# A two-layer interaction network: the step order of TensorE and ScalarE rearranged

**Profile.** How to read it: one execution, slowest core, us unless ns; L and a number is a source line. 1 busy time by engine, 2 the same in 40 slices (tenths; PEclk the granted TensorE clock), 3 DMA queues, 4 the chain that set the end, 5 groups by cost and what they waited for, 6 DMA issues and landing times. The chain is left out here.

```text
span 2817.3 us, 86706 instructions
## 1 busy us (share of the span) xinstructions
PE 2566.9 (91%) x32220; PEld 1884.6 (67%) x32220; DVE 2114.9 (75%) x1564; ACT 1814.9 (64%) x4246; POOL 1948.7 (69%) x1489
## 2 busy tenths in 40 slices
PE   0499999999999999999999999999999999993689
PEld 0367777777777767766767777667777777761587
DVE  2488898888888888887888888878888888872100
ACT  0277777777777777776777777767777777772001
POOL 6799877777989866677989767678998677640000
PEclk9899999999999999999999999999999999996799
DMA  4867766766677666666677666666776667668770
GB/s 121 118 157 167 176 167 163 169 170 168 157 174 172 164 161 174 165 159 163 166 163 173 158 165 171 161 157 168 167 165 172 170 159 170 169 166 145 144 135 0
DMA packets 888063, 444.41 MB, mean 158 GB/s; under 512 B 601940, under 2 KB 884644, under 8 KB 886357
## 3 DMA queue, kind: packets, MB, share of 16 engines
q1 hardware_dynamic: 881077, 435.33, 64.3%
q0 software_dynamic: 6560, 3.39, 1.3%
HBM read 242.74 MB, written 206.65 MB: 160 GB/s over the span
## 5 line engine op out<-in xcount | busy, mean ns | idle before, releaser
L620 DVE TENSOR_TENSOR ex<-ex,ps_r 128x2000 f32<-128x2000 f32 x512 | 1114.9, 2219 | 216.6 <-ACT ps_r L698 214.0
L678 ACT ACTIVATE ex<-ps_phi 128x400 f32<-128x400 f32 x2560 | 1134.0, 519 | 104.1 <-PE ps_phi L795 103.4
L795 PE MATMUL ps_phi<-t_rows,reused 128*128 128x200 bf16 x5120 | 649.1, 255 | 68.9 <-ACT ex L678 43.7
L858 PE MATMUL ps_o<-reused,xt 128*128 128x200 f32 x3328 | 674.2, 342 | 0.0
L806 PE MATMUL ps_z<-ex,zsel 128*32 128x200 f32 x10240 | 646.9, 342 | 0.2 <-ACT ex L678 0.2
L507 POOL TENSOR_TENSOR reused<-reused 128x1600 f32<-128x1600 f32 x128 | 464.7, 3630 | 250.1 <-DVE reused L650 249.2
L795 PEld LDWEIGHTS ps_phi<-t_rows,reused 128*128 128x128 bf16 x5120 | 455.1, 122 | 269.6 <-ACT ex L678 172.9
L858 PEld LDWEIGHTS ps_o<-reused,xt 128*128 128x128 f32 x3328 | 554.1, 193 | 2.2
L687 ACT COPY xt<-ps_phi 128x384 f32<-128x384 f32 (+2 forms) x512 | 246.5, 481 | 284.2 <-PE ps_phi L848 281.9
L824 PE MATMUL ps_s<-ex,vst 128*32 128x200 f32 x8192 | 403.2, 338 | 25.3 <-DVE ex L620 24.8
L848 PE MATMUL ps_phi<-ident,reused 128*128 128x128 f32 (+1 forms) x1664 | 292.9, 290 | 128.6 <-POOL reused L507 116.6
(11 more groups left out here) (71 smaller groups left out, 1745.0 us busy)
## 6 DMA issues: line engine op xcount, KB each, us to landing
scr_r<-rz SPq DMA_DIRECT2D x128, 800.0 KB, 4.5
r_rows<-scr_r SPq DMA_DIRECT2D x256, 400.0 KB
t_rows<-scr_t SPq DMA_DIRECT2D x128, 400.0 KB, 4.2
reused<-scr_d SPq DMA_DIRECT2D x512, 80.0 KB
scr_t<-t_split SPq DMA_DIRECT2D x256, 150.0 KB
scr_s<-s_st SPq DMA_DIRECT2D x512, 50.2 KB
scr_t<-t_split SPq DMA_DIRECT2D x128, 100.0 KB
scr_d<-in_blank SPq DMA_DIRECT2D x2, 5280.0 KB, 23.5
```

What stands on the lines that cost most here:

```text
L620: nc.vector.tensor_tensor(e, e, ps_r[qh][:, 0:2 * G].unsqueeze(1).to_broadcast([P, FG, 2 * G]), ALU.mult).then_inc(norm_done, 1)
L678: nc.scalar.activation(ex[par][:, j, 2 * qh:2 * qh + 2, :].rearrange("p q g -> p (q g)"), slot("p", p)[:, 0:2 * G], ACT.Exp).then_inc(ex_r ...
L795: mm = nc.tensor.matmul(slot("p", p)[:, i * G:i * G + G], a_diag[par][:, q * KH + kh, fg:KL * F:FG], t_rows[par][:, q * KH + kh, :], start ...
L858: mm = nc.tensor.matmul(ps_o[:, 0:J], xt[:, g, i * P:i * P + P], cw0_sb[:, ct, :], start=(ct == 0), stop=(ct == CT - 1))
```

**Old kernel.**

| | before |
|---|---|
| time, median of 3 runs (lowest to highest) | 2799.69 us (2798.38 to 2805.77) |
| the profiled execution: its time, its span | 2819.37 us, 2817.3 us |
| mean granted TensorE clock | 0.976 of full |
| PE busy | 2566.9 us, 91% |
| DVE, POOL, ACT busy | 2114.9 us (75%), 1948.7 us (69%), 1814.9 us (64%) |
| exponential of one pair of logits, L678, ACT | 2560 of 519 ns |
| copy of a transposed group, L687, ACT | 512 of 481 ns |
| multiply by the reciprocals, L620, DVE | 512 of 2219 ns |
| first product and subtraction of layer 0, L462 and L467, POOL | 128 each, 2902 and 2894 ns |
| last product of layer 0, L507, POOL | 128 of 3630 ns, 250.1 us idle before |

**Task.**

```python
def _cin(inputs, params):              # inputs: (512, 40, 32)
    res = inputs
    outs = []
    for wq, wk, wv, cw in params:      # layer 0: 40 rows in res, layer 1: 200
        x0_wk = inputs * wk
        x0_wv = inputs * wv
        xi_wq = res * wq
        phi = jnp.einsum('bfk,bgk->bkfg', x0_wk, xi_wq)
        alpha = jax.nn.softmax(phi, axis=2)
        x = alpha * jnp.transpose(x0_wv, (0, 2, 1))[:, :, :, None]
        x = x.reshape(Bb, Kk, -1)
        out = jnp.einsum('bkc,cj->bjk', x, cw[0])   # 200 columns j
        outs.append(out)
        res = out
    return jnp.concatenate(outs, axis=1).sum(axis=-1)
...
h = jnp.concatenate([z, dense_ctx], axis=1)
h = jnp.maximum(h @ W_top1 + b_top1, 0.0)
h = jnp.maximum(h @ W_top2 + b_top2, 0.0)
y = h @ W_top3
```

**Change tried.** No instruction's operands and no amount of work change, only the order within a tick on PE and ACT, with the PSUM rotation `ORDER` and its waits following it. A wait of `turn` on the copy of the group before is dropped, and `free` looks back through the rotation for the last user that exists. On PE, `sum_k(k, 1)` and `sum_k_last` move to earlier rounds; `layer1(l, 0)`, `layer1(l, 1)` and `layer1(l, 2)` stand one by one in the second half; `sum_k(m, 0)` moves behind `sum_f` 9. On ACT, the copy of `out0` moves from behind two exponentials to behind five, and the copies `turned`, `spread`, `s_st` and `z0_st` take new places.

```diff
--- before.py
+++ after.py
@@ -67,8 +67,8 @@
 DD = 16
 ZC = [(0, 0, P), (1, P, J - P)]
 ROT = 3
-ORDER = ([("x", 0), ("p", 0), ("p", 1), ("x", 1), ("p", 2), ("p", 3), ("x", 2), ("p", 4), ("p", 5), ("x", 3)]
-         + [("p", i) for i in range(6, NPAIR)])
+ORDER = [("x", 0), ("p", 0), ("p", 1), ("p", 2), ("x", 1), ("p", 3), ("p", 4), ("p", 5), ("p", 6), ("x", 2), ("p", 7), ("p", 8),
+         ("p", 9), ("p", 10), ("p", 11), ("x", 3), ("p", 12), ("p", 13), ("p", 14), ("p", 15), ("p", 16), ("p", 17), ("p", 18), ("p", 19)]
 VW = 40
 ZW = J // Q
 SOUT = 16 * Q
@@ -702,34 +702,40 @@
                 if on(c, l):
                     turned(0)
                 if on(c, n):
-                    exps(0, 1)
+                    exps(0, 1, 2)
+                if on(c, l):
+                    turned(1)
+                if on(c, n):
+                    exps(3, 4)
                 if on(c, o):
                     act.wait_ge(main_done, after(c, o, TG, TG))
                     act.wait_ge(z0_ps, after(c, o, 1, 0))
                     nc.scalar.copy(out0[:], ps_o[:, 0:J]).then_inc(out0_ready, 1)
-                if on(c, l):
-                    turned(1)
-                if on(c, n):
-                    exps(2, 3)
-
-                if on(c, l):
-                    turned(2)
-                if on(c, n):
-                    exps(4, 5)
+                if on(c, n):
+                    exps(5)
                 if on(c, a):
                     act.wait_ge(logit_seq, after(c, a, 2, 2))
                     x = prob[1 - par][:].rearrange("p g f -> p (g f)")
                     nc.scalar.activation(x, x, ACT.Exp).then_inc(l0_exp, 1)
-
+                if on(c, n):
+                    exps(6)
                 if on(c, l):
-                    turned(3)
-                if on(c, n):
-                    exps(6, 7)
-
+                    turned(2)
+                if on(c, n):
+                    exps(7, 8, 9, 10)
                 if on(c, k):
                     act.wait_ge(s_ps, after(c, k, KH, KH))
                     act.wait_ge(s_out, after(c, k, SOUT, 0))
                     nc.scalar.copy(s_st[:, :, 0:G], ps_s[:, 0:2 * G].rearrange("p (r g) -> p r g", r=2)).then_inc(s_sb, 1)
+                if on(c, n):
+                    exps(11)
+                if on(c, l):
+                    turned(3)
+                if on(c, m):
+                    spread(m, 0)
+                    spread(m, 1)
+                if on(c, n):
+                    exps(12, 13, 14, 15, 16, 17)
                 if on(c, o):
                     act.wait_ge(z0_ps, after(c, o, 1, 1))
                     if isinstance(o, int) and o % SEG == 0 and not early(c, o, 2 * SEG):
@@ -737,21 +743,10 @@
                         act.wait_ge(z0_out, chunks(chunk_of(c, o), 2 * 16 * Q, (o % STEPS // SEG - 1) * 16 * Q))
                     ho, so = half_of(o, h)
                     nc.scalar.copy(z0_st[:, ho, so].rearrange("p o j -> p (o j)"), ps_s[:, 2 * G:2 * G + ZW]).then_inc(z0_sb, 1)
-                if on(c, n):
-                    exps(8, 9, 10)
-                if on(c, m):
-                    spread(m, 0)
-                    spread(m, 1)
-
-                if on(c, n):
-                    exps(11, 12, 13)
-
-                    exps(14, 15, 16)
                 if on(c, m):
                     spread(m, 2)
-
-                if on(c, n):
-                    exps(17, 18, 19)
+                if on(c, n):
+                    exps(18, 19)
                 if on(c, m):
                     spread(m, 3)
 
@@ -769,16 +764,15 @@
 
                 def free(kind, i):
 
-                    at_ = ORDER.index((kind, i))
-                    was, w = ORDER[(at_ - ROT) % len(ORDER)]
-                    if was == "x":
-                        if on(c, l):
-                            pe.wait_ge(xt_sb, after(c, l, TG, w + 1))
-                    elif at_ >= ROT:
-                        if on(c, n):
-                            pe.wait_ge(ex_ready, after(c, n, NPAIR, w + 1))
-                    elif on(c, n) and not early(c, n, 1):
-                        pe.wait_ge(ex_ready, after(c, n, NPAIR, w + 1 - NPAIR))
+                    for at_ in range(ORDER.index((kind, i)) - ROT, -2 * len(ORDER), -ROT):
+                        was, w = ORDER[at_ % len(ORDER)]
+                        back = -(at_ // len(ORDER))
+                        if was == "x" and on(c, l - back):
+                            pe.wait_ge(xt_sb, after(c, l, TG, w + 1 - TG * back))
+                            return
+                        if was == "p" and on(c, n - back):
+                            pe.wait_ge(ex_ready, after(c, n, NPAIR, w + 1 - NPAIR * back))
+                            return
 
                 def logits(*pairs):
 
@@ -840,7 +834,6 @@
 
                     if g == 0:
                         pe.wait_ge(x_ready, after(c, l, 1, 1))
-                    pe.wait_ge(xt_sb, after(c, l, TG, g))
                     free("x", g)
                     x = prob[par][:].rearrange("p g f -> p (g f)")
                     for i, ct in enumerate(XGS[g]):
@@ -874,57 +867,74 @@
                     logits(0, 1)
                 if on(c, o):
                     layer1(o, 3)
+                if on(c, n):
+                    logits(2)
                 if on(c, l):
                     turn(1)
                 if on(c, n):
-                    logits(2, 3)
+                    logits(3)
+
+                if on(c, n):
                     sum_f(n, ex[par], 0)
 
+                if on(c, n):
+                    logits(4, 5)
+
+                if on(c, k):
+                    sum_k(k, par, 1, range(Q))
+
+                if on(c, n):
+                    logits(6)
                 if on(c, l):
                     turn(2)
                 if on(c, n):
-                    logits(4, 5)
+                    logits(7)
+
+                if on(c, k):
+                    sum_k_last(k, par)
+                if on(c, n):
                     sum_f(n, ex[par], 1)
 
+                if on(c, n):
+                    logits(8, 9, 10)
+
+                if on(c, n):
+                    sum_f(n, ex[par], 2)
+                    sum_f(n, ex[par], 3)
+
+                if on(c, n):
+                    logits(11)
                 if on(c, l):
                     turn(3)
-                if on(c, n):
-                    logits(6, 7)
+                    layer1(l, 0)
+                if on(c, n):
+                    logits(12, 13, 14)
                 if on(c, l):
-                    layer1(l, 0)
-                if on(c, n):
-                    sum_f(n, ex[par], 2)
-                if on(c, k):
-                    sum_k(k, par, 1, range(Q))
+                    layer1(l, 1)
+                if on(c, n):
+                    logits(15, 16)
+
+                if on(c, n):
+                    sum_f(n, ex[par], 4)
                 if on(c, o):
                     sum_out0()
-                if on(c, k):
-                    sum_k_last(k, par)
-
-                if on(c, n):
-                    logits(8, 9, 10)
-                if on(c, l):
-                    layer1(l, 1)
-                if on(c, n):
-                    sum_f(n, ex[par], 3)
-
-                    logits(11, 12, 13)
+                if on(c, n):
+                    sum_f(n, ex[par], 5)
+
+                if on(c, n):
+                    logits(17)
                 if on(c, l):
                     layer1(l, 2)
                 if on(c, n):
-                    sum_f(n, ex[par], 4)
-
-                    logits(14, 15, 16)
-                    sum_f(n, ex[par], 5)
+                    logits(18, 19)
+
+                if on(c, n):
                     sum_f(n, ex[par], 6)
-
-                    logits(17, 18, 19)
                     sum_f(n, ex[par], 7)
+                    sum_f(n, ex[par], 8)
+                    sum_f(n, ex[par], 9)
                 if on(c, m):
                     sum_k(m, 1 - par, 0, range(Q))
-                if on(c, n):
-                    sum_f(n, ex[par], 8)
-                    sum_f(n, ex[par], 9)
 
             pipeline(pe, tick)
```

More of the change, by code:

```diff
@@ L885, in tick @@
                 if on(c, n):
-                    logits(4, 5)
-                    sum_f(n, ex[par], 1)
-                if on(c, l):
-                    turn(3)
-                if on(c, n):
-                    logits(6, 7)
-                if on(c, l):
-                    layer1(l, 0)
-                if on(c, n):
-                    sum_f(n, ex[par], 2)
-                if on(c, k):
-                    sum_k(k, par, 1, range(Q))
-                if on(c, o):
-                    sum_out0()
+                    logits(7)
                 if on(c, k):
@@ L904, in tick @@
                 if on(c, n):
+                    sum_f(n, ex[par], 1)
+                if on(c, n):
                     logits(8, 9, 10)
+                if on(c, n):
[3 more added lines that the diff above has]
+                    logits(11)
```

(16 more changed lines are left out.)

**After the run.** The kernel now needs 1.6% less time.

The kernel after takes 2755.59 us (median of 4 runs, 2753.9 to 2759.45) against 2802.72 us for the kernel before in the same comparison (2798.38 to 2805.77): 47 us less, a ratio of 0.9835 with a 95% interval of 0.9814 to 0.9855. The profiled execution of the kernel before lay 17 us above its median, so the two spans, 2817.3 and 2757.5 us, differ by more, 59.8 us. What follows of steps and waits is read from these two profiled executions.

What follows compares the result with a forecast made beforehand. ScalarE was taken to pace the first half of a step, GpSimd the steps with gathers; 72 steps gaining 0.5 us make 36 us, and 2799.7 less 34 gives 2766 us, with 8 chances in 10 for 2722 to 2812 us.

Steps and rivals of the forecast that it cites:

- the short rounds of the first half: First half of a step: ScalarE needs 1.5 us per old round, TensorE about 1.3 us; weighted sums move into these rounds.
- ScalarE paces the rounds of the first half, and filling them is the gain: First half of a step: logits' weight loads wait about 1 us a step for exponentials; weighted sums put there add no work.
- The last sums ahead of the last weighted sum let the reciprocal start earlier, if VectorE is through by then: End of step: denominators' last sums precede the 1.56 us weighted sum; earlier reciprocal if VectorE's multiplies are done; no gain priced.
- Steps without gathers gain 0.5 us, 36 us in all: Steps without gathers, 18 of 32 and 72 in all: each gains 0.5 us, together 36 us.
- Steps with gathers gain hardly anything, since GpSimd is full in them: Steps with gathers, 14 of 32 and 56 in all: GpSimd is almost always busy, so they stay near 19.3 us.
- The way to a slower kernel, out0 and t_rows late and the large exponential in the way: Layer 0: out0 about 0.7 us later, large exponential blocks short rounds; 0.3 us lost per step gives 2838 us; slower: 0.17.

Runs made afterwards that it cites:

- second execution: The kernel after, unchanged, run and profiled again in a later comparison: 2768.69 us, ratio 0.9797 to the kernel before.

**Why the prediction was right, and where its reasons were not.**

The time forecast was 2766 us and the time measured 2755.59 us, down by 47 us where 34 were forecast. The forecast added up a gain of 0.5 us in each step without gathers (72 of them, 36 us, written as 34 in the last subtraction) and hardly anything in the others. These two terms are borne out in kind. The place that the forecast gave for the gain, the first half of a step, is not, so that the closeness of the number is in part luck: 0.5 us was estimated for a place that brought nothing.

**The main cause.** It is the order of the second half of a step together with its end, not the short rounds of the first half. With the first half left as before and only the second half and the end rearranged, the kernel had a ratio of 0.9815 to the kernel before; the whole change had 0.9797 beside it. Two things came together there, and the starts of the matmuls in the kept traces tell them apart. For each pair of neighbours on TensorE (what kind of matmul follows what kind) the 10th percentile of the time from start to start, over all eight traces, is taken as the time that the pair takes undisturbed. Added up over the order of a kernel, that gives what its order alone costs; the rest is waiting, and a granted clock a little under full. It is an estimate; with the 2nd to the 50th percentile instead, the difference between the two orders stays at 0.19 to 0.21 us. Means of 100 steps (21st to 121st reciprocal), us per step:

| kernel | order alone | rest | step |
|---|---|---|---|
| before | 17.29 | 1.78 | 19.07 |
| before, the last weighted sum moved behind the last denominators | 17.29 | 1.83 | 19.12 |
| after, that one move undone | 17.09 | 1.83 | 18.92 |
| second half and end as after, first half as before | 17.08 | 1.64 | 18.72 |
| after, two profiled executions | 17.08 | 1.47 and 1.60 | 18.56 and 18.69 |
| before, without the later gathers | 17.29 | 1.62 | 18.91 |
| after, without the later gathers | 17.08 | 1.16 | 18.25 |

*Neighbours, 0.21 us a step.* In the old order denominators stood three times a step right behind first-layer matmuls, with 0.262 us from start to start. In the new order logits stand there, with 0.169 us, and the denominators follow logits or each other. That alone is 0.28 us less; other pairs give 0.07 us back. Over 126 intervals 0.21 us are 26 us, of the 60 us by which the first two profiled executions differ.

*Waits, 0.31 us a step (0.18 in the second execution).* In the old order ScalarE stood still about 2 us a step (202.3 us in 2000) until the last weighted sum of an older step was through; 1.5 us of first-layer matmuls, among others, stood ahead of that sum on TensorE. Its later exponentials and its copies of the reciprocals came behind it: VectorE waited 128.2 us for those copies, and the weighted sums' weight loads 38.3 us for VectorE's multiplies. With the second half and the end rearranged these three waits fell to 46.6, 29.6 and nothing, and in the whole change to nothing, 11.6 and 3.6 us. That the first of them brought on the others is argued from this order of events; no run moved the first-layer group alone.

**The end of the step needs the rest, and the rest needs it.** The last weighted sum moved behind the last denominators in the old kernel, and nothing else, made it 0.3% slower (ratio 1.003): the last two groups of denominators then ran into the exponentials, with 98.8 us of idle weight loads and 25.2 us of idle matmuls in 2000 us that were not there before. Other waits went in exchange (the weighted sums' 38.3 us for multiplies, and 13 of the 19.7 us for t_rows), and the row of the table stayed nearly as it was. The whole change without that move kept 0.8 of its 1.65 to 2.0 points (ratio 0.992): the reciprocal waited for TensorE 88.2 us in 2000, which it doesn't in the kernel after, and the data that hang on it came late. What it kept is what the table gives to the neighbours: its order alone is 0.20 us shorter than before, while its rest, 1.83 us, is no smaller. So, by this estimate, the cheaper neighbours count by themselves, and the waits go only when both parts are in place.

**Point by point.**

- *ScalarE paces the rounds of the first half, and filling them is the gain*: this step failed. With these rounds untouched the kernel was as fast within 0.2 points. The 105.1 us of the logits' weight loads, from which the forecast read the loss, are for the most part no wait: 313 of 329 times it is the idle time of 0.32 us that stands in every step behind denominators, and in the faster kernel the row is longer, 139.5 us. The transposes' row, 66.6 us for copies, is the same 0.32 us each time, 0.3 at the longest. It is gone in the kernel after because logits, not denominators, stand ahead of those transposes.
- *The last sums ahead of the last weighted sum let the reciprocal start earlier, if VectorE is through by then*: right, with the condition. In the kernel after, the reciprocal never waits for TensorE in 2000 us. It wasn't priced, and is worth 0.85 to 1.2 points once the rest is in place.
- *Steps without gathers gain 0.5 us, 36 us in all*: right in kind, and near in size. The first profiled execution shows 0.76 us in 74 intervals, 56.5 us, the second 0.53 us, 39.3 us. The forecast had set it by what TensorE loses in the short rounds, not by the neighbours and the waits of the second half.
- *Steps with gathers gain hardly anything, since GpSimd is full in them*: right. They gained 3.6 us in 52 intervals, 0.07 each (8.9 us in the second execution). Without the later gathers the change was worth 81 us instead of 55. Three gathers a step stand on GpSimd ahead of the product that the next transposes wait for, with 0.95 us for each of two and 2.65 us for the third in one step, and 1.28 us in the mean of 200. By the Trainium skill, DMA: Bandwidth & Descriptors, section SWDGE vs HWDGE vs iDMA, a DMA issued from GpSimd has its descriptors computed there in software; these rows agree with that as far as they go, since they show GpSimd busy for the gathers.
- *The way to a slower kernel, out0 and t_rows late and the large exponential in the way*: the second did happen, in the steps with gathers. TensorE's idle time before logits, for exponentials, rose from 0.9 to 14.7 us in 2000, and in the step looked at it stands where GpSimd is late. The first did not: VectorE waits 202.7 us for out0 instead of 14.5, but the kernel is faster all the same, and the logits' wait for t_rows was 12.2 us against 19.7 (23.1 when the kernel after ran again, so no trend).

What stays open: which of the moves within the second half takes away the waits, and how much of the 0.31 us each is worth. They were only run together. The first half alone wasn't run either; that it adds nothing is read from two kernels that have the rest in common.

**What to carry to other kernels.**

Before a row of idle weight loads is called a wait, divide it by its count: when every time has the same length, and some of them have nothing to wait for, it belongs to the order of the work, and it goes away with another neighbour, not with a faster partner. Here such rows made up most of what looked like waiting for ScalarE. Then look for the longest wait of an engine that isn't the busiest: here ScalarE's 2 us in mid-step. Move a block of independent work to where the other engine needs time to catch up, and try such moves together, for one alone may only carry the wait to the next place. Before counting the gain, ask in which steps another engine is full: GpSimd kept most of it from 52 of 126 steps.

**What the runs showed of the hardware.**

On TensorE a change from one kind of matmul to another took a time of its own in these traces, the same in every step. In this stretch of the kernel after a group of denominators (L800, weights of 128x32) is followed by logits (L789, weights of 128x128); each row is start, us:

```profile
1196.55 0.55 PE L800 MATMUL ps_z<-ex,zsel 128*32 128x200 f32 x8
...
1196.92 0.27 PE L860 MATMUL ps_s<-reused,onesq 128*4 128x50 f32 x8
...
1197.00 0.52 PE L800 MATMUL ps_z<-ex,zsel 128*32 128x200 f32 x8
1197.45 0.16 PEld L789 LDWEIGHTS ps_phi<-t_rows,reused 128*128 128x128 bf16 x2 [0.32 <-ACT ex L678]
1197.46 0.37 PE L789 MATMUL ps_phi<-t_rows,reused 128*128 128x200 bf16 x2
```

The profile puts the 0.32 us down to an exponential that ended meanwhile. But the logits start 0.46 us behind the group's start, and in 292 of 323 such places between 500 and 2500 us the idle time is 0.3 to 0.4 us and the time from start to start 0.457 us in the median, 0.454 us at the 10th percentile: nothing was lost here against the quickest. The 0.37 us behind the first group are no measure for it, since other matmuls follow there (L860). The undisturbed times from one matmul's start to the next, by kind, in all traces: layer 1 to denominators 0.262 us and to logits 0.169; denominators to logits 0.264, to transposes 0.262, to weighted sums 0.148; logits to denominators 0.179 and to transposes 0.085. No run tested what makes the difference. The type alone does not: layer 1, transposes and denominators are all f32, and layer 1 to transposes takes 0.169 us where layer 1 to denominators takes 0.262. Between the last two the weights change from 128 to 32 columns.

A true wait of the weight loads does cost time, about 0.2 us less than the profile shows. In the old kernel with the last weighted sum moved, the loads before the last two groups of denominators were idle 0.31 and 0.63 us, each 105 times in 2000 us, where without a wait they have no idle time. Their matmuls started 0.25 and 0.57 us behind the ones before them instead of 0.15: 0.10 us lost of 0.31, and 0.42 us of 0.63. That this kernel was only 0.3% slower comes in the main from other waits that went.
